# Rotary products of q and k on VectorE straight from PSUM, their sums and low halves on GpSimd, in a fused transformer block on 8 cores

## The diff under test

ScalarE's copy with the bias is gone. VectorE reads the projection in PSUM, adds a bias scaled by 256 and multiplies by cosine or sine (tables divided by 256), four operations a pair; GpSimd does the two sums and the two low halves. The projections alternate between the two `ring` banks and the third PSUM pair. The low halves of the weights of v and of the output are spread over the four pairs, and the list behind the projections is reordered.

```diff
-AFTER_QK = [("v", 0, 0), ("v", 0, 1), ("t2", 0), ("max", 0, 0), ("max", 0, 1), ("max", 1, 0), ("v", 1, 0), ("max", 1, 1), ("v", 1, 1),
-            ("max", 2, 0), ("max", 2, 1), ("t2", 1), ("max", 3, 0), ("v", 2, 0), ("max", 3, 1), ("v", 2, 1), ("max", 4, 0), ("t2", 2),
-            ("max", 4, 1), ("mt", 0), ("max", 5, 0), ("v", 3, 0), ("max", 5, 1), ("v", 3, 1), ("max", 6, 0), ("t2", 3), ("max", 6, 1)]
+AFTER_QK = [("v", 0, 0), ("v", 0, 1), ("max", 0, 0), ("max", 0, 1), ("max", 1, 0), ("v", 1, 0), ("max", 1, 1), ("v", 1, 1),
+            ("max", 2, 0), ("max", 2, 1), ("v", 2, 0), ("max", 3, 0), ("v", 2, 1), ("max", 3, 1), ("t2", 0), ("max", 4, 0),
+            ("max", 4, 1), ("mt", 0), ("max", 5, 0), ("v", 3, 0), ("max", 5, 1), ("v", 3, 1), ("max", 6, 0), ("max", 6, 1)]
-T2_STEP = {4 + h: h for h in range(5)}
+T2_STEP = {1 + h: h for h in range(8)}
...
+        def proj_bank(n, c):
+            return pairs[2][:, c, :] if n % 2 else ring[c][:, :]
...
+            def rotate(n):                              # GpSimd
+                for c in range(2):
+                    pool.wait_ge(proj_free[c], n + 1)
+                pool.wait_ge(q_cos, 2 * n + 2)
+                for c in range(2):
+                    if n:
+                        pool.wait_ge(q_hi, 2 * (n - 1) + c + 1)
+                        pool.wait_ge(q_lo, 2 * (n - 1) + c + 1)
+                    nc.gpsimd.tensor_tensor(q_rot[:, c, :], q_cosined[:, c, :], q_sined[:, c, :], ALU.add).then_inc(q_sum, 1)
+            def rotated_low(n):
+                for c in range(2):
+                    pool.wait_ge(q_hi, 2 * n + c + 1)
+                    if n >= 2:
+                        pool.wait_ge(stacked[n - 2], 16 * 6)
+                    nc.gpsimd.tensor_tensor(qhl[:, n % 2, c, 1, :], q_rot[:, c, :], qhl[:, n % 2, c, 0, :], ALU.subtract).then_inc(q_lo, 1)
+            for n in range(len(PAIRS_KQ)):
+                rotate(n)
+                rotated_low(n)
...
+            for n in range(1, len(PAIRS_KQ)):           # TensorE
                 for c in range(2):
-                    ps, filled = ring_turn("proj", m, r, c)
-                    project(ps, m, r, c).then_inc(filled, 1)
+                    if n >= 2:
+                        pe.wait_ge(proj_free[c], n - 1)
+                    project(proj_bank(n, c), *PAIRS_KQ[n], c).then_inc(proj_filled[c], 1)
+            for c in range(2):
+                pe.wait_ge(proj_free[c], len(PAIRS_KQ) - 1)
...
-            rope_bias(0, 0)                             # ScalarE
-            rope_bias(0, 1)
             high(3)
             for n in range(4):
-                if n < 3:
-                    rope_bias(n + 1, 0)
-                    rope_bias(n + 1, 1)
-                else:
+                if n == 3:
                     v_high(0)
                 rope_high(n)
...
-                nc.vector.tensor_tensor(q_cosined, qb[:, s, :, :], rope[:, 0:1, :].to_broadcast([P, 2, S]), ALU.mult).then_inc(q_cos, 1)
-                nc.vector.tensor_tensor(q_sined[:, :, :], qb[:, s, :, :], rope[:, 1:3, :], ALU.mult).then_inc(q_sin, 1)
...
+                m, r = PAIRS_KQ[n]                      # VectorE
                 if n:
                     dve.wait_ge(q_sum, 2 * n)
+                for c in range(2):
+                    dve.wait_ge(proj_filled[c], n + 1)
+                    bias = bqk[:, "qk".index(m) * KT + 2 * r + c:][:, 0:1]
+                    nc.vector.scalar_tensor_tensor(out=q_cosined[:, c, :], in0=proj_bank(n, c), scalar=bias, in1=rope[:, 0, :],
+                                                   op0=ALU.add, op1=ALU.mult).then_inc(q_cos, 1)
+                    nc.vector.scalar_tensor_tensor(out=q_sined[:, 1 - c, :], in0=proj_bank(n, c), scalar=bias, in1=rope[:, 1 + c, :],
+                                                   op0=ALU.add, op1=ALU.mult).then_inc(proj_free[c], 1)
...
-            low(2, range(KT))
             dve.wait_ge(rope_in, 16)
+            dve.wait_ge(bias_set, 1)
             for n in range(4):
-                if 0 < n <= HALF_PAIRS:
-                    rotated_low(n - 1)
                 rotation_products(n)
-                if n > HALF_PAIRS:
-                    rotated_low(n - 1)
-                rotate(n)
-                low(3, ((0, 1), (2,), (), ())[n])
+                m, quarters = ((2, (0, 1)), (2, (2, 3)), (3, (0, 1)), (3, (2, 3)))[n]
+                low(m, quarters)
             v_low(0)
-            rotated_low(3)
-            low(3, (3,))
```

More of the change, by code:

```diff
@@ L63, in ring_uses @@
 def ring_uses():
-    uses = [("proj", m, r, c) for m, r in PAIRS_KQ for c in range(2)]
-    uses += [use[0:2] for use in AFTER_QK if use[0] in ("mt", "t2") or use[0] == "v" and use[2] == 0]
+    uses = [use[0:2] for use in AFTER_QK if use[0] in ("mt", "t2") or use[0] == "v" and use[2] == 0]
     for h in range(H):
@@ L102, in ring_turns @@
     for i, use in enumerate(ring_uses()):
-        k = i % 2 if use[0] == "proj" else 0 if use[0] in ("v", "pv") or use == ("ssq", 0) else 1
+        k = 0 if use[0] in ("v", "pv") or use == ("ssq", 0) else 1
         at[use] = (k, count[k])
@@ L199, in block_kernel @@
         z16 = sb("z16", [P, 2, KT], F16)
+        bqk = sb("bqk", [P, 2 * KT])
         cint, cint16, ncint16 = sb("cint", [P, KT]), sb("cint16", [P, KT], F16), sb("ncint16", [P, KT], F16)
@@ L248, in block_kernel @@
         pair_filled, pair_free = sems("pair_filled", 3), sems("pair_free", 3)
-        q_cos, q_sin, q_sum, q_hi, q_lo = (sem(s) for s in ("q_cos", "q_sin", "q_sum", "q_hi", "q_lo"))
+        proj_filled, proj_free, bias_set = sems("proj_filled", 2), sems("proj_free", 2), sem("bias_set")
+        q_cos, q_sum, q_hi, q_lo = (sem(s) for s in ("q_cos", "q_sum", "q_hi", "q_lo"))
         stacked = sems("stacked", len(PAIRS_KQ))
@@ L500, in project @@
                 pe.wait_ge(w_lo, 2 * KT if m == "q" else KT)
-                return split_product(ps[:, :], lambda p, k: wqkvo[:, n, p, k, i * P:(i + 1) * P], lambda q, k: nx[:, q, k, :], ks)
+                return split_product(ps, lambda p, k: wqkvo[:, n, p, k, i * P:(i + 1) * P], lambda q, k: nx[:, q, k, :], ks)
             def project_v(t, part):
@@ L565, in project_output @@
                 return mm
-            first = [ring_turn("proj", *PAIRS_KQ[0], c) for c in range(2)]
             for k in range(KT):
                 pe.wait_ge(nx_lo, k + 1)
-                for c, (ps, filled) in enumerate(first):
-                    mm = project(ps, *PAIRS_KQ[0], c, [k])
+                for c in range(2):
+                    mm = project(proj_bank(0, c), *PAIRS_KQ[0], c, [k])
                     if k == KT - 1:
-                        mm.then_inc(filled, 1)
-            for m, r in PAIRS_KQ[1:]:
+                        mm.then_inc(proj_filled[c], 1)
+            for n in range(1, len(PAIRS_KQ)):
                 for c in range(2):
-                    ps, filled = ring_turn("proj", m, r, c)
-                    project(ps, m, r, c).then_inc(filled, 1)
+                    if n >= 2:
[3 more added lines that the diff above has]
+                pe.wait_ge(proj_free[c], len(PAIRS_KQ) - 1)
             for use in AFTER_QK:
+                if use == ("max", 1, 0):
+                    for c in range(2):
+                        pe.wait_ge(proj_free[c], len(PAIRS_KQ))
                 {"max": score_maxima, "v": project_v, "mt": transpose_maxima, "t2": t2_layer}[use[0]](*use[1:])
@@ L705, in _ @@
             high(2)
[L707 to L715, removed]
             def rope_high(n):
@@ L727, in v_high @@
                 nc.scalar.activation(v[:, t, :, 0:HD], ring[k][:, :].rearrange("p (h d) -> p h d", h=H), ACT.Copy, scale=UNSCALE).then_inc(v_hi, 1)
-            rope_bias(0, 0)
-            rope_bias(0, 1)
             high(3)
             for n in range(4):
-                if n < 3:
-                    rope_bias(n + 1, 0)
-                    rope_bias(n + 1, 1)
-                else:
+                if n == 3:
                     v_high(0)
                 rope_high(n)
-            exponential(1)
             act.wait_ge(emb_step, 8)
@@ L757, in maxima_row @@
                 nc.scalar.copy(mrow[96:128, g % 2, :], ring[k][:, :].bitcast(F16)[96:128, 0:S]).then_inc(ring_free[k], 1)
-            for kind, n, *part in AFTER_QK[3:]:
+            for kind, n, *part in AFTER_QK[2:]:
                 if kind == "v" and part == [1]:
@@ L764, in _ @@
                 elif kind == "t2":
-                    t2_part(n)
+                    exponential(1)
             def exponentials(h, j):
@@ L891, in ternary @@
                 nc.vector.tensor_scalar(below[:, k, :], wp[:, k, :], wscale[:, 0:1], -0.5, ALU.mult, ALU.is_lt).then_inc(tern_done, 1)
+            nc.vector.tensor_scalar(bqk[:, :], vecs[:, VEC_AT["bq"][0]:VEC_AT["bk"][1]], W_SCALE, None, ALU.mult).then_inc(bias_set, 1)
             dve.wait_ge(abs_summed, 1)
@@ L996, in rotation_products @@
             def rotation_products(n):
-                s = n % 2
```

(40 more changed lines are left out.)

## The program it belongs to

```python
x = xn * (1 + scale) + shift                       # first conditioning, from c
nx = ada_rmsnorm(x, time_emb, w_norm1, t1...)      # needs a small MLP, t1
q = (nx @ wq + bq).reshape(b, s, 16, 32)
k = (nx @ wk + bk).reshape(b, s, 16, 32)
v = (nx @ wv + bv).reshape(b, s, 16, 32)
q = q * cos + rotate_half(q) * sin                 # the rotation
k = k * cos + rotate_half(k) * sin
probs = softmax(q @ k.T / sqrt(32))
x = x + (probs @ v) @ wo + bo
nx = ada_rmsnorm(x, time_emb, w_norm2, t2...)      # a second small MLP, t2
return x + (gelu(nx @ w_gate) * (nx @ w_up)) @ w_down
```

## Baseline

| | |
|---|---|
| time, median of 3 runs | 322.97 us (322.9 to 323.44) |
| profiled execution | 325.95 us; span of its slowest core 324.0 us, of the others 317.4 to 323 us |
| busy, whole span | PE 276.9, DVE 203.3, ACT 151.7, POOL 62.5 us |
| 60 to 65 us | PE 5.00, DVE 4.91, ACT 2.27, POOL 0.00 us of 5; clock 1.00; DMA engines busy throughout |
| 75 to 80 us | PE 5.00, DVE 4.65, ACT 3.28, POOL 0.00 us of 5; clock 0.50 |
| 90 to 95 us | PE 5.00, DVE 4.65, ACT 0.87 us of 5; clock 1.00 |
| 100 to 105 us | PE 4.33, DVE 5.00, ACT 4.18, POOL 3.57 us of 5; clock 1.00 |

### Profiler output for the unedited kernel

One profiled execution on the slowest core, in us unless ns is written; L12 is line 12 of the kernel. 1 busy time (PEld: TensorE's weight loads), 2 busy tenths in 40 slices (PEclk: granted clock), 3 DMA queues, 4 the chain that ended last, 5 costly groups with the idle time before them and its releaser, 6 DMA issues.

```text
span 324.0 us, 4671 instructions; the slowest of 8 cores (317.4 to 324.0 us)
## 1 busy us (share of the span) xinstructions
PE 276.9 (85%) x1796; PEld 150.5 (46%) x1796; DVE 203.3 (63%) x296; ACT 151.7 (47%) x213; POOL 62.5 (19%) x71
## 2 busy tenths in 40 slices
PE   0299969999988887666977769999999999999995
PEld 0299924464545654343533634444444444444442
DVE  1295879898999899979983673625343525351113
ACT  1525585534248999866665233424242434331110
POOL 1001100000006866687881200000000000000000
PEclk9999999995999999978978758889999999999999
DMA  5999894699500800068004415051400000000003
GB/s 161 358 333 330 299 301 115 88 117 123 64 16 2 206 8 19 2 157 249 1 2 194 147 50 194 0 196 21 173 2 0 0 0 2 0 0 2 1 0 129
DMA packets 8277, 32.93 MB, mean 102 GB/s; under 512 B 1184, under 2 KB 4896, under 8 KB 6176
## 3 DMA queue, kind: packets, MB, share of 16 engines
q1 hardware_dynamic: 8256, 32.64, 37.0%
HBM read 27.92 MB, written 1.05 MB: 89 GB/s over the span
## 4 chain that ended last, share of the span: by engine, by line
PE 53%; DVE 15%; DMA 8%; issue 7%; ACT 7%; POOL 4%; SPq 3%; POOLq 1%; ACTq 0%; DVEq 0%
PE ring L428 20%; PE pair L428 14%; PE pair L640 12%; DMA mods_w<-in_t 6%; DVE mx L1026 5%; POOL probs L385 3%; DVE probs L1081 3%; ACT p L774 3%; DMA attn_area<-qhl 2%; DVE probs L1077 2%; PE ring L545 2%; PE pair L563 2%; PE pair L469 1%; ACT probs L781 1%; SPq L299 1%
## 5 line engine op out<-in xcount | busy, mean ns | idle before, releaser
L428 PE MATMUL pair<-nx,attn_area 128*128 128x512 f16 x192 | 46.3, 401 | 2.4 <-DVE nx L980 2.4
L385 POOL TENSOR_TENSOR probs<-p,probs 128x512 f16<-128x512 f32 x32 | 44.4, 1389 | 19.7 <-ACT probs L781 14.3
L640 PE MATMUL pair<-hT,attn_area 128*128 128x512 f16 x192 | 44.3, 383 | 0.0
L428 PE MATMUL ring<-nx,attn_area 128*128 128x512 f16 x192 | 43.8, 385 | 0.0
L1026 DVE TENSOR_REDUCE mx<-pair 128x2 f32<-128x1024 f32 x32 | 38.2, 1214 | 1.4 <-PE pair L520 1.3
L774 ACT ACTIVATE p<-pair 128x1024 f32<-128x1024 f32 x32 | 33.1, 1034 | 7.7 <-POOL probs L385 5.0
L428 PEld LDWEIGHTS pair<-nx,attn_area 128*128 128x128 f16 x192 | 19.6, 102 | 27.8 <-issue 6.7
L545 PE MATMUL ring<-v,probs 128*128 128x65 f16 x512 | 19.2, 197 | 13.0 <-POOL probs L385 8.9
L428 PEld LDWEIGHTS ring<-nx,attn_area 128*128 128x128 f16 x192 | 19.0, 99 | 23.4 <-issue 3.2
L640 PEld LDWEIGHTS pair<-hT,attn_area 128*128 128x128 f16 x192 | 18.9, 99 | 23.1 <-issue 1.8
L1081 DVE TENSOR_TENSOR probs<-p,probs 128x512 f16<-128x512 f32 x32 | 26.8, 838 | 1.0 <-ACT probs L781 0.4
(11 more groups left out here) (128 smaller groups left out, 369.8 us busy)
## 6 DMA issues: line engine op xcount, KB each, us to landing
mods_w<-in_gud SPq DMA_DIRECT2D x4, 1536.0 KB, 7.8
mods_w<-in_t SPq DMA_DIRECT2D x1, 3072.0 KB, 13.7
attn_area<-qhl SPq DMA_DIRECT2D x24, 128.0 KB, 7.2
stage<-in_gud SPq DMA_DIRECT2D x2, 1536.0 KB, 7.7
probs<-in_gud SPq DMA_DIRECT2D x2, 1536.0 KB, 6.8
probs<-in_w_proj SPq DMA_DIRECT2D x4, 512.0 KB, 9.2
mods_w<-in_t SPq DMA_DIRECT2D x1, 2048.0 KB, 19.3
attn_area<-in_wqkvo SPq DMA_DIRECT2D x2, 1024.0 KB, 23.1
```

The costliest lines, as they stand in the source:

```text
L385: nc.gpsimd.tensor_tensor(probs[:, h % 2, 1, keys], p32[:, j, S:2 * S], probs[:, h % 2, 0, keys], ALU.subtract).then_inc(p_lo_second, 1)
L428: mm = nc.tensor.matmul(ps, lhs(p, k), rhs(q, k), start=(k == 0 and p + q == 0), stop=(k == KT - 1 and (p, q) == PARTS[-1]))
L640: mm = nc.tensor.matmul(bank[m], wdn[:, f // GF % 4, p, f % GF, m * P:(m + 1) * P], hT[:, q, f % 3, :], start=(f == 0 and p + q == 0), sto ...
```

## Timing with the edit

Slower: a run takes 1.8% more time than it did.

The changed kernel took 329.56 us (median of 4 runs, 327.96 to 330.45) against 323.21 us; the ratio is 1.0181, with a 95% interval from 1.0147 to 1.0215. It is slower by about 6 us. The spans of its eight cores are 323.8 to 326.1 us. They differ from the changed kernel's by more than 6 us, since the time is that of the slowest core.

The account below looks back on a forecast made before the run. VectorE's maxima were taken to set the pace up to the first attention step, after the stacking transfers. Terms -4 + 2.8 + 1 + 0.3 came to about nothing, leaned to -0.5 us: 322.4 us, range 319.8 to 325.2.

Parts of the forecast that it names:

- a slight lean to faster: Whole kernel: GpSimd takes all its share beside TensorE, so -0.5 us; faster by over 0.2% had chance 0.43.
- VectorE's maxima set the pace in the list: From the stacking transfers of q and k up to the first attention step, VectorE's maxima, 1.22 us each, bound the time.
- The gain of 4 us at the start: Before the maxima: rotation work leaves VectorE and ScalarE, so the first maximum starts at about 73.2 us instead of 77.25 us.
- The first scores: Behind the projections: stacking of q and k, which the score maxima wait for, lands 2 to 3 us earlier than 74.5 us.
- The products from PSUM: In the rotation of q and k: VectorE's multiplications reading PSUM cost about 0.75 us each.
- a GpSimd sum: In the rotation: one GpSimd operation costs about 1.39 us, a pair with two sums and two lows 5.6 us.
- The idle time directly behind the layer: At t2's hidden layer, 3.99 us on TensorE amid the maxima: VectorE idles 2.5 to 3 us.
- three PSUM pairs were to cover 3.5 us: During t2's hidden layer: buffered scores keep VectorE busy about 3.5 us, less some eaten by v's parts.
- The slow clock behind the layer: After t2's hidden layer: slow v matmuls (2.77 us for six, not 1.46) now fall among waiting maxima, some 1 us more.
- The three small t2 layers more in the attention steps: In the attention steps: three small t2 layers moved there cost 0.2 to 0.5 us.
- -4 + 2.8 + 1 + 0.3, about nothing: Whole kernel, in us: earlier first maximum, VectorE idle at t2's hidden layer, slow clock after it, small t2 layers in attention steps.
- The route named for the slow side: Rotation and maxima: GpSimd slows VectorE's products, stacking no earlier, idle and slow clock stay: 324.8 us; slower by over 0.2%: 0.35.

## Afterwards

### Why the prediction missed

It forecast 322.4 us, 319.8 to 325.2, with a slight lean to faster. Measured were 329.56 us, 1.8% above before.

The main cause is the reordering, not the new division of the rotation. With the old order put back and the new division kept, the kernel took 322.86 us, ratio to before 0.997 (0.9946 to 0.9994); with the new order alone in the kernel before it took 331.11 us, ratio 1.022 (1.0182 to 1.0257). The heaviest piece is t2's hidden layer, 32 thin float32 matmuls, which the new order puts between the eighth and the ninth of the fourteen maxima of the list behind the projections. While TensorE works on it, and then at a low clock on the matmuls behind it, VectorE runs dry. With the layer and VectorE's reading of it back ahead of the first maximum, and all else as changed, it was 324.53 us, ratio 1.0037 (1.0009 to 1.0065), so 4.7 of some 6 us came back.

Below, "the list" ends where VectorE starts its first low half of the probabilities, and "the steps" are what lies between that and the last transposition of the attention's output.

- That VectorE's maxima set the pace in the list, and that the layer filled the wait for the transfers before, was right. VectorE idled 0.7 us among the list's maxima before and 7.7 us after.
- The gain of 4 us at the start was mis-sized. The first maximum starts at a median of 76.3 us before (cores with undisturbed clock) and 75.1 us after, about 1 us. One us of the forecast was in the row that it started from: 77.25 us was read on a core with a lower clock. The first scores, forecast 2 to 3 us earlier than 74.5 us, start at a median of 72.2 us, which is 1.3 us earlier than on the undisturbed cores before (73.5 us). The products from PSUM cost 0.75 us as forecast. But a GpSimd sum took 1.65 us, not the 1.39 us that stood in the estimate, and VectorE waited 1.16 us for the sums ahead of each of the last three pairs; and two low halves of weights beside GpSimd took 2.35 us, where they took 1.29 us before, the last two of them shortly ahead of the first maximum.
- The idle time directly behind the layer was forecast at 2.5 to 3 us and measured at 2.37 us: the size is close. Its working was not: three PSUM pairs were to cover 3.5 us, but VectorE had waited 0.51 us for the maximum just before the layer, so the pairs can have held little when it began.
- The slow clock behind the layer was put at 1 us: too small. VectorE idled 0.35, 1.63 and 0.51 us in the stretch that TensorE ran at a granted clock of 0.60 and 0.72. With 16 wide float16 matmuls of the same length in the layer's place the clock stayed at 1.00 up to 95 us, and the way from the first maximum to the end of the list was 2.8 us shorter. The kernel took 327.78 us, 1.8 us less, which by itself would not be clear of the spread of the times. The slow stretch of before, at 75 to 80 us, stayed as well (0.50 behind a wait of 2.74 us of TensorE): the layer brought a second one.
- The idle time in front of the layer had no term of its own. The parts of v, with one PSUM bank between them, wait 1.49 us for VectorE's reading of the part before, and VectorE idles 0.30, 1.17, 0.87 and 0.51 us, some 2.9 us in all, of which the first two belong in part to the low clock up to 80 us: six matmuls of v took 2.74 and 2.17 us there, not 1.46 us. Putting these parts back besides the layer made the list 2.0 us shorter, but the kernel took 325.0 us (ratio 1.0043), no less than with the layer's move alone; its slowest cores had the lower clock in the steps or behind them.
- The three small t2 layers more in the attention steps (steps 0 to 7, counted from 0, have one each) were put at 0.2 to 0.5 us, 0.3 in the sum: too small by some seven times. The steps took 77.3 us instead of 75.3 us, at a granted clock of 0.93 in both at the median, and with the hidden layer and v already back, putting the small layers back too took the ratio from 1.0043 to 0.997, 2.4 us. Steps 5 and 6 became 5.5 and 5.4 us long where they were 4.5 or 4.6 and 4.4 us. The price counted only busy time; missing was the hand-over of the PSUM bank, which the transpositions in steps 5 and 6 share. The timelines of TensorE, ScalarE and VectorE in step 6 of the changed kernel:

```profile
132.06 0.95 PE L463 MATMUL ring<-z,mods_w 128*128 128x1 f32 x8
133.76 0.66 PE L580 MATMUL ring<-ident,osb 128*128 128x128 f32 x4 [0.75 <-ACT y L766]
```

```profile
133.40 0.31 ACT L766 ACTIVATE y<-ring,vecs 128x1 f32<-128x1 f32 x1
134.45 0.69 ACT L810 ACTIVATE nx<-ring,vecs 128x512 f16<-128x512 f32 x1 [0.75 <-PE ring L580]
```

```profile
135.32 1.23 DVE L1029 TENSOR_REDUCE mx<-pair 128x2 f32<-128x1024 f32 x1 [0.86 <-PE pair L547]
```

The layer is done at 133.0 us, but ScalarE reads it only behind its four exponentials of the step, at 133.4 us; the transposition waits 0.75 us for that, and ScalarE and VectorE then wait for TensorE.

The step that failed is the sum: "-4 + 2.8 + 1 + 0.3, about nothing". The first term should have been about -1, the clock about 2.5 to 2.8 and the steps 2.0, and the 2.9 us of idle time ahead of the layer were missing. The route named for the slow side (GpSimd's couples slow VectorE's products, the stacking lands no earlier, the idle time behind t2 and the slow clock stay) was right in the last two; GpSimd slowed VectorE's low halves of weights and not its products, and 324.8 us was still too small.

For the list the loss divides well. From the first maximum to its end it took 20.1 us before and 27.9 us after. With the hidden layer and VectorE's reading of it ahead of the maxima it took 22.3 us, and with the old places of the parts of v besides, 20.3 us. With nearly all of the layer left out at its late place it took 24.6 us, because TensorE then waited 2.09 us for VectorE to read the layer's bank behind the next maximum and came back at the low clock; with that reading one place earlier, 22.4 us.

What stays open is why the time of the slowest core doesn't follow the list. With the layer left out the kernel still took 327.47 us (ratio 1.0136, 1.0102 to 1.017), and with the reading one place earlier 326.33 us (1.0127, 1.0051 to 1.0203). What the list gave back the steps took in part: 80.1 and 78.7 us instead of 77.3 us. With the layer ahead but the reading left late it was 326.95 us (1.0162, 1.0072 to 1.0252) and the steps took 80.0 us. The longer steps go with a lower granted clock in them: within a single execution, that with the 16 wide matmuls, they took 76.5 us on cores with 0.96 and 79.9 us on a core with 0.87. Why the clock in the steps differs from kernel to kernel and from core to core no run shows.

### What to carry to other kernels

Where one engine sets the pace and is fed through a few buffers, a long item that the feeding engine does in between costs its length less what the buffers hold when it begins, and then what the feeder's clock does behind it; put such an item where the feeder waits anyway. Price a small item moved into a full pipeline by its hand-over too: who must read its buffer, behind what that reader stands, and who needs the buffer next. When a change divides work anew and reorders it at once, time each half alone: here one was worth 0.3% at most and the other cost 2%. And compare kernels stage by stage, with the granted clock of each stage beside it: here the steps of one and the same kernel differed by over 3 us between the cores of one execution, more than most single edits were worth.

### What the runs showed of the hardware

The granted clock of TensorE depended on what it had done before. Behind 32 float32 matmuls of one column (3.63 us, shown as busy throughout) it fell from 1.00 to a mean of 0.60 over the 5 us from 90 to 95 us, that is, partly at 1.2 GHz instead of 2.4. Behind 16 float16 matmuls of 512 columns (3.62 us, also shown as busy throughout) it was 1.00 over the same 5 us. The Trainium skill, "TensorE: Matmul & The Clock Gate", Part 1, says of the clock gate: "the default state is throttled, and activity releases the throttle". The traces agree as far as waits go: behind TensorE's wait of 2.74 us the clock was 0.50 from 75 to 80 us.

The time of a whole stage went with its clock: the attention steps took 73.8 us at a granted clock of 0.98 and 78.0 us at 0.87, on cores of one execution with the old order and the new division.

VectorE's low halves of weights, which read two tensors in SBUF, took 2.35 us a couple beside GpSimd's work and 1.29 us without it, while the products, with one operand in PSUM, kept their 0.75 us. The Trainium skill, "GPSIMD Engine Reference", section Specifications, has the SBUF interfaces shared with VectorE, with contention where VectorE's instruction has two SBUF inputs. The trace agrees.

GpSimd took 1.65 us for one sum of two float32 tiles into float32, 3.26 us for two, and 2.26 us for two low halves into float16; VectorE's couples of the same work took 1.29 us each in the kernel before.
